# Attention and the shared expert of a DiT block in another order of work

## The edit

- FFN pass p runs beside window p + 1, not p + 2. Its `up` and `rank` run beside the second group's scores, the first half of its `down` beside the next exponentials, the second half in a new part, `open_window`, that begins the window after that.
- In window 0 the second group's scores run beside the first group's exponentials, and the weights are loaded and split there.
- A window's remaining values, denominators, residual, second norm and turned tokens are moved into `open_window`, beside that second half of `down`.
- The split operands go from SBUF to their stacked place in SBUF by 24 transfers per group (32 rows of 1 KB each), not to a DRAM buffer (1 transfer) and back (6 transfers).
- The last pass's `up` runs beside the second part of the routing; the waits of ScalarE and VectorE at the unit `experts` are gone; POOL's split of a weight block is cut into four instructions; constants and bias columns are made later.

```diff
+    def open_window(w):
+        b = 2 * w - 1
+        downs = [shared_down(w - 2, 1)] if w >= 2 else []
+        score = scores(2 * w * UNITS + EARLY, (2 * w + 1) * UNITS) if w < WINDOWS else iter(())
+        placed = [scatter(0, EARLY_GROUPS)] if w == WINDOWS else []
+        for _ in value_step(b * QT + QT - 1):
+            next(score, None)
...
+        earlier = [tokens(b - 1)]
+        chain = [average(b), norm2(b)]
+        n = 0
+        while chain:
+            n += 1
+            one_of(chain, 2)
+            one_of(downs, 2 if n < 8 else 1)
+            if n > 1:
+                one_of(earlier)
+            if n < 5:
+                next(score, None)
+            one_of(placed)
...
+        last, rows = [tokens(b)], [rows2(b)]
+        while last:
+            one_of(last)
+            one_of(rows)
+            one_of(downs, 2)
+        one_of(rows, 3)
+        one_of(downs, 99)
...
     def scores_and_up(w):
+        a = 2 * w
+        score = scores((a + 1) * UNITS, (a + 2) * UNITS)
+        rows = max_rows(a)
+        for n, _ in enumerate(shared_up(w - 1)):
+            if n >= 3:
+                next(rows, None)
+            next(score, None)
...
+    def exponentials_and_down(w):
+        downs = [shared_down(w - 1, 0)] if w else []
         for k, g in enumerate((2 * w, 2 * w + 1)):
...
             for i in range(UNITS):
                 add("exp", g, i)
+                next(score, None)
...
+                if i % 2:
+                    one_of(downs)
...
-    for w in range(WINDOWS):
-        p = w - 2
-        if p == 0:
-            for _ in weights:
-                pass
-        together(scores_and_up(w), shared_up(p) if p >= 0 else iter(()), 22 / 12)
-        together(exponentials_and_down(w), shared_down(p) if p >= 0 else iter(()), 1)
-    together(scores_and_up(WINDOWS), beside(shared_up(6), scatter(0, EARLY_GROUPS)), 1)
-    together(shared_down(6), route(1), 2)
+    exponentials_and_down(0)
+    for _ in weights:
+        pass
+    for w in range(1, WINDOWS):
+        open_window(w)
+        scores_and_up(w)
+        exponentials_and_down(w)
+    placed = open_window(WINDOWS)
+    routing = [route(1)]
+    for _ in shared_up(7):
+        one_of(routing, 2)
+        one_of(placed, 1)
+    one_of(routing, 99)
+    one_of(placed, 99)
     for _ in scatter(EARLY_GROUPS, GROUPS):
         pass
...
     add("experts")
     add("gather", 0)
-    for _ in shared_up(7):
-        pass
...
-                    dma(parts_dram[g % 2].rearrange("a p c -> p a c"), split[g % 2][:, :, :]).then_inc(s_parts, 16)
-                    sp.wait_ge(s_parts, 16 * (g + 1))
-                    for dst, parts in ((QS[s], (0, 1, 0)), (KS[s], (2, 2, 3))):
-                        for k, which in enumerate(parts):
-                            dma(dst[HD * k:HD * k + HD, :, :],
-                                parts_dram[g % 2, which].rearrange("(h p) c -> p h c", p=HD)).then_inc(s_stack[s], 16)
+                    for h in range(GH):
+                        for dst, parts in ((QS[s], (0, 1, 0)), (KS[s], (2, 2, 3))):
+                            for k, which in enumerate(parts):
+                                dma(dst[HD * k:HD * k + HD, h, :],
+                                    split[g % 2][HD * h:HD * h + HD, which, :]).then_inc(s_stack[s], 16)
...
-                elif kind == "experts":
-                    act.wait_ge(s_pv, GROUPS * QT)
-                    act.wait_ge(s_logit, GROUPS)
-                    act.wait_ge(s_xt, GROUPS)
-                    act.wait_ge(s_scatter, 16 * GROUPS * TOPK)
...
-                elif kind == "experts":
-                    dve.wait_ge(s_pv, GROUPS * QT)
-                    dve.wait_ge(s_scatter, 16 * GROUPS * TOPK)
```

More of the change, by code:

```diff
@@ L34 @@
 DROPPED = 1 << 14
+STACK = 6 * GH
 WIDE = RANK * 3
@@ L68, in value_step, with average @@
             yield
-    def finish(g):
+    def average(g):
         for q in range(QT):
@@ L77, in finish, with norm2 @@
         yield
-        for name, gaps in (("stats2", 1), ("aggr2", 1), ("rstd2", 4), ("norm2", 1), ("x2_hi", 1), ("x2_lo", 1)):
+    def norm2(g):
+        for name, gaps in (("stats2", 1), ("aggr2", 1), ("rstd2", 4), ("norm2", 1)):
             add(name, g)
@@ L81, in finish, with rows2 @@
                 yield
+    def rows2(g):
+        for name in ("x2_hi", "x2_lo"):
+            add(name, g)
+            yield
     def tokens(g):
@@ L97, in max_rows, with scores @@
             add("row", g, h)
+    def scores(first, last):
+        for n in range(first, last):
+            add("score", n // UNITS, n % UNITS)
+            yield
     def shared_weights():
-        add("w_load", 0)
-        add("w_load", 1)
-        yield
         for k in range(8):
@@ L107, in shared_weights @@
             yield
+        add("late_fills")
+        add("b2_parts")
         add("wd", E)
@@ L117, in shared_up, with shared_down @@
             yield
[L119 to L123, removed]
+    def shared_down(p, c):
+        for fb in range(FB):
+            add("down", p, c, fb)
             yield
-            add("y", p, c)
+        add("y", p, c)
     def route(part):
@@ L130, in route @@
             yield
-        for _ in range(12 if part == 0 else 2):
+        for _ in range(8 if part == 0 else 2):
             yield
@@ L142, in scatter @@
                 yield
-    def one_of(streams):
-        while streams and over(streams[0]):
-            streams.pop(0)
-    def scores_and_up(w):
-        values = [value_step((2 * w - 1) * QT + QT - 1)] if w else []
-        side = [finish(2 * w - 1)] if w else []
-        for k, g in enumerate((2 * w, 2 * w + 1)):
[L152 to L173, removed]
-                            pass
[L175 to L185, removed]
@@ L187, in exponentials_and_down, with one_of @@
-    def exponentials_and_down(w):
-        for k, g in enumerate((2 * w, 2 * w + 1)):
+    def one_of(streams, n=1):
+        for _ in range(n):
+            while streams and over(streams[0]):
+                streams.pop(0)
+    def open_window(w):
[5 more added lines that the diff above has]
+            next(score, None)
+        if w < WINDOWS:
+            add("turn_v", 2 * w)
+        earlier = [tokens(b - 1)]
[10 more added lines that the diff above has]
+            one_of(placed)
+        if w < WINDOWS:
+            add("turn_v", 2 * w + 1)
+            add("load", 2 * w + 2) if 2 * w + 2 < GROUPS else None
+        one_of(earlier, 9)
+        last, rows = [tokens(b)], [rows2(b)]
[5 more added lines that the diff above has]
+        one_of(downs, 99)
+        for _ in score:
+            pass
+        if w < WINDOWS:
+            add("parts", 2 * w)
+            if 2 * w + 3 < GROUPS:
+                add("load", 2 * w + 3)
+        return placed
@@ new lines, in scores_and_up @@
+    def scores_and_up(w):
+        a = 2 * w
[5 more added lines that the diff above has]
+            next(score, None)
+        for _ in score:
+            pass
+        add("parts", a + 1)
+    def exponentials_and_down(w):
+        downs = [shared_down(w - 1, 0)] if w else []
+        for k, g in enumerate((2 * w, 2 * w + 1)):
+            score = iter(())
@@ L189, in exponentials_and_down @@
             if k == 1:
-                side = [finish(g - 1)]
+                side = [average(g - 1), norm2(g - 1), rows2(g - 1)]
                 if w == WINDOWS - 1:
                     side.append(early)
+                elif w == 0:
+                    side.append(weights)
             elif w < WINDOWS - 1:
                 side = [prepare(n) for n in (g + 2, g + 3)]
+                if w == 0:
+                    score = scores(UNITS, 2 * UNITS)
             else:
@@ L201, in exponentials_and_down @@
                 add("exp", g, i)
-                if k == 0 and i >= 4:
+                next(score, None)
+                if k == 0 and w and i >= 4:
                     next(rows, None)
+                if w == 0 and k == 0 and i % 4 == 3:
+                    next(weights, None)
                 if i >= 4 * k:
-                    for _ in range(3 if k and i < 6 else 2):
-                        one_of(side)
+                    one_of(side, 3 if k and i < 6 else 2)
                 if g == GROUPS - 2:
@@ L216, in exponentials_and_down @@
                     one_of(values)
+            if k == 0 and w == 0:
+                add("parts", 1)
+                for _ in rows:
+                    pass
             while side:
                 one_of(side)
[L220 to L227, removed]
-            pass
+        one_of(downs, 99)
     def beside(*streams):
@@ L237, in work_order @@
     add("load", 1)
+    add("small")
+    add("w_load", 0)
     weights = shared_weights()
[L239 to L244, removed]
-    add("fills")
-    early = route(0)
-    for w in range(WINDOWS):
-        p = w - 2
-        if p == 0:
-            for _ in weights:
-                pass
```

(106 more changed lines are left out.)

## The computation

```python
# x, ctx: 8 x 256 x 512 float32; attention sees them as 4 batches of (8 heads x 64) x 512,
# the FFN as 2048 tokens of 512
def cross(q, k, v, k_length):          # q = layernorm(x), k = v = ctx
    s = SCALE * log(k_length)
    attn = softmax(s * einsum('bhdq,bhdk->bhqk', qh, kh))
    return einsum('bhqk,bhdk->bhdq', attn, vh)
x = x + cross(layernorm(x), ctx, ctx, itok)

xt = layernorm(x)                      # 2048 tokens
top_p, top_i = top_k(softmax(xt @ gate_w), 2)   # 8 experts, 320 places per expert and choice
for k in range(2):                     # tokens are put into their expert's places, in token order
    y = gelu(buf @ w1[e] + b1[e]) @ w2[e] + b2[e] + gelu(buf @ wd[e]) @ wu[e]
    out += gathered(y) * top_p
sh = gelu(xt @ sw1 + sb1) @ sw2 + sb2 + gelu(xt @ swd) @ swu   # shared expert, F = 2048
x = x + out + 0.2 * sh
```

## The kernel as it stood

| | |
|---|---|
| median of 3 runs | 1562.67 us (1562.64 to 1564.92) |
| profiled execution, its own time | 1561.68 us |
| its span | 1559.8 us |
| mean granted TensorE clock | 0.969 |
| busy PE / DVE / ACT / POOL | 1443.5 / 778.0 / 701.0 / 222.8 us |

### One profiled run, no edit

How to read it: one execution, slowest core, us unless ns; L and a number is a source line. 1 busy time by engine, 2 the same in 40 slices (tenths; PEclk the granted TensorE clock), 3 DMA queues, 4 the chain that set the end, 5 groups by cost and what they waited for, 6 DMA issues and landing times. The chain is left out here.

```text
span 1559.8 us, 27099 instructions
## 1 busy us (share of the span) xinstructions
PE 1443.5 (93%) x11352; PEld 1000.5 (64%) x11368; DVE 778.0 (50%) x1287; ACT 701.0 (45%) x1013; POOL 222.8 (14%) x195
## 2 busy tenths in 40 slices
PE   5868999999999999958999999999999999999992
PEld 1124445363636354535688888998888888888881
DVE  8688566483746474512462553626345262553600
ACT  3756646455555546421543434535344343434401
POOL 6131000000000000342100211102021120200101
PEclk9969999999999999979999999999999999999996
DMA  6432212213131310104342443536344352542302
GB/s 218 149 129 75 88 28 75 62 44 86 48 89 29 94 28 22 35 8 129 111 157 88 134 121 117 129 97 168 103 127 119 120 142 85 141 115 78 53 1 34
DMA packets 92059, 143.31 MB, mean 92 GB/s; under 512 B 15401, under 2 KB 36025, under 8 KB 91938
## 3 DMA queue, kind: packets, MB, share of 16 engines
q1 hardware_dynamic: 79650, 116.37, 23.0%
q0 software_dynamic: 12288, 25.21, 9.5%
HBM read 109.47 MB, written 32.06 MB: 91 GB/s over the span
## 5 line engine op out<-in xcount | busy, mean ns | idle before, releaser
L1481 PE MATMUL banks<-hidden,w2h 128*128 128x0 bf16 x2048 | 324.6, 276 | 0.0
L775 ACT ACTIVATE hidden<-banks,scales 128x512 f32<-128x512 f32 x256 | 172.6, 687 | 150.1 <-PE banks L1302 149.4
L1481 PEld LDWEIGHTS banks<-hidden,w2h 128*128 128x128 bf16 x2048 | 198.2, 98 | 29.3
L1481 PE MATMUL banks<-hidden,w2l 128*128 128x0 bf16 x1024 | 198.5, 275 | 0.0
L972 DVE TENSOR_REDUCE rowmax<-banks 128x1 f32<-128x512 f32 x256 | 169.6, 681 | 49.5 <-PE banks L1272 49.3
L1378 PE MATMUL banks<-w2h,hidden 128*128 128x512 bf16 x512 | 188.9, 387 | 0.0
L867 ACT ACTIVATE hf<-banks,b1cols 128x640 f32<-128x640 f32 x128 | 101.5, 793 | 182.0 <-PE banks L1456 181.3
L1096 DVE TENSOR_TENSOR w1l<-stage,w1h 128x2048 bf16<-128x2048 f32 x32 | 73.3, 2292 | 194.3 <-ACT w1h L843 194.3
L1456 PE MATMUL banks<-eth,w1l 128*128 128x0 bf16 x1024 | 135.9, 276 | 0.0
L1456 PE MATMUL banks<-eth,w1h 128*128 128x0 bf16 x1024 | 135.9, 276 | 0.0
L1456 PE MATMUL banks<-etl,w1h 128*128 128x0 bf16 x1024 | 135.9, 276 | 0.0
(11 more groups left out here) (167 smaller groups left out, 1981.7 us busy)
## 6 DMA issues: line engine op xcount, KB each, us to landing
stage<-in_L_ffn_w SPq DMA_DIRECT2D x64, 1024.0 KB, 5.4
split_parts<-hidden SPq DMA_DIRECT2D x16, 512.0 KB, 3.0
hidden<-in_L_ffn_sw SPq DMA_DIRECT2D x8, 1024.0 KB, 5.6
QS<-split_parts SPq DMA_DIRECT2D x48, 128.0 KB, 2.5
KS<-split_parts SPq DMA_DIRECT2D x48, 128.0 KB, 2.8
xin<-in_x SPq DMA_DIRECT2D x16, 256.0 KB, 2.8
cin<-in_ctx SPq DMA_DIRECT2D x16, 256.0 KB, 3.0
out_rows<-xin SPq DMA_DIRECT2D x16, 256.0 KB, 2.0
```

The lines of the kernel that those rows point to most:

```text
L775: ac.activation(prob[n % NPH], bank(score_bank[unit]), ACT.Exp, scale=scales[:, g // 2:g // 2 + 1]).then_inc(s_exp, 1)
L1481: issued = mm(half_of(bank(b0 + j)).shape_from_register(bank_cols(e, j)), w[:, fb, rows], half_of(a[:, fb, :], j).shape_from_register(slot ...
```

## Timing with the edit

The edit cost 1.7% of the run time.

The changed kernel takes 1591.16 us (median of 8 runs, 1586.19 to 1592.64) against 1564.51 us of the kernel before beside it: a ratio of 1.0169, 95% interval 1.0155 to 1.0183. It is slower by some 27 us. The profiled execution has a span of 1590.3 us.

A forecast was written before the change was run, and what follows sets the result against it. TensorE was taken to set the time once FFN work is mixed in, but not at the attention's two ends. Experts starting near 728 us, 48 us earlier, gave 1562.7 - 48 = 1515 us, range 1492 to 1542.

The forecast's parts named there:

- First FFN work at 85 us: End of the front: first FFN matmul at about 85 us, 56 us earlier, after one window with two overlapped groups.
- GpSimd's splitting of the weights (33 us): Window 0: its floor is the weights, POOL needing about 4.06 us per block, some 33 us for eight, beside 32 exponentials.
- the copies' issues: SyncE's queue: 24 small copies of each group's splits cost more issues, expected to matter only before the first scores.
- The stretch from the first FFN matmul to the last values: Middle: seven windows of 84 us instead of six, less one opening, so attention ends near 653 us.
- the feared idling of 10 us in each of eight openings: Window openings: a serial chain of denominators, norm and turn, covered only by half a down pass, might idle TensorE.
- The 20 us taken off for an opening: Middle: one opening of about 20 us subtracted from the seven windows of 84 us.
- The tail of 75 us: Attention's end to experts: the routing chain of 32 scatters, table and gather needs about 75 us; experts start near 728 us.
- its 22.6 us of ScalarE's waits: Behind the attention, before the change: ACT waits 22.6 us for other engines and 7.8 us for the scatters.
- The strongest way to the other side: Openings idle TensorE 10 us in eight windows, weights delay window 0 by 20 us: about 1575 us; chance of slower 0.06.

## Looking back

### Why the prediction was wrong

The forecast was 1515 us, faster; the kernel became slower, 1591.16 us, ratio 1.0169 (1.0155 to 1.0183). The main cause of the measured slowdown is the new way of the split operands: 24 small copies per group, each of which holds SyncE's in-order queue for about 0.62 us, 15.2 us per group. One store and six loads, the wait for the store included, took 5.7 us from first issue to last in the first group and 12.5 us in the second. Put alone into the old order of work, these copies made the kernel slower by 1.15% (0.92 to 1.38%), some 18 of the 27 us; taken out of the changed kernel, they gave back 14.5 us. The rest is the new order, which alone is slower by 0.72% (0.51 to 0.94%; the two don't add up exactly): it is not the gain that was forecast.

The sum of the forecast had three terms.

- **First FFN work at 85 us: wrong, 141.5 us.** This is the step that failed. The forecast let one window of two groups run before the first FFN matmul, bounded it by GpSimd's splitting of the weights (33 us) and said that the copies' issues would matter only before the first scores, so it put them at nothing. The copies cost 13.3 us of the miss of 56.5 us: with the old way of the splits the first FFN matmul came at 128.2 us. The weight loads cost 15.5 us more: with six of the eight loads left out as well it came at 112.7 us. ScalarE takes its work in order, and the rows of groups 0 and 1 (the row maxima that the exponentials need) stood behind weight splits that waited for loads, which stood behind the copies in the queue; TensorE waited 28.2 us in two pieces ahead of the exponentials (19.6 us with the old way of the splits, 5.2 us without the loads). The last 27.7 us are a mis-sized term: two groups' exponentials and the first opening are longer in series than the 85 us assumed. No run took them apart; in that last trace TensorE waited 16.0 us for VectorE's row maxima, 8.7 us of it while VectorE worked beside GpSimd's memsets and on constants that the change had moved there. GpSimd's splits weren't the floor: in that run they were done at 63.3 us.
- **The stretch from the first FFN matmul to the last values, 7 x 84 - 20 = 568 us: right,** 559.0 us. TensorE was busy 542.1 of the 560 us from 140 to 700 us, so the feared idling of 10 us in each of eight openings did not come. The 20 us taken off for an opening had no row behind them.
- **The tail of 75 us: too short, 106.5 us,** though it did fall from 130.6 us. The last pass's `up` tiles took 45 us; held back until they were done, the scatters let the same tiles through in 23 us. So the scatters that GpSimd issues meanwhile stretch the tiles. That was in the trace of the kernel before, too: the forecast named its 22.6 us of ScalarE's waits, as waits for other engines, and gave them no term in its 75 us. The second part of the routing went along with these tiles; issued at their head, it let the experts start 12.7 us earlier, 1.0094 against 1.0169. The tail was then still 94.4 us (699.9 to 794.3 us): 52 us from the first scatter to the gather and 41 us from there to the experts. So the chain itself is some 19 us longer than the 75 us, for which the forecast showed no sum, and no run took these apart.

The misses add up: 1515 + 56.5 - 9 + 31.5 = 1594 us. In terms of the order alone: a window that is moved from the two ends into the middle adds 53.2 us there (686.1 - 128.2 against 645.9 - 141.2 us), the tail gives 25.8 us back, and the front, which should have given the rest and more, only 13.0 us. A front without copies and six of the loads gives 28.5 us, and that kernel is a little faster than the kernel before (0.9975, 0.9964 to 0.9985). As the kernel before kept all its loads, this is no price of the order alone.

The strongest way to the other side that the forecast named had the weights holding window 0 back by 20 us, which is about what was measured for the loads, and 80 us of idling in the openings, which did not come. Its terms add up to 1515 + 80 + 20 = 1615 us, not to the 1575 us that it gave; that 1575 us lies nearer to the measured time than the forecast is luck.

### What to carry to other kernels

Count the issues on a queue, not only the bytes and the landing time, and ask what stands behind them in the same queue and in the same in-order engine: here a shorter way for the data delayed weights, and through them rows that had nothing to do with either. When a pipeline is started one stage earlier, size the new start by the longest in-order chain through all engines, each wait included, not by one engine's busy time. Whether another engine's queue would take the copies without this cost was not tried. A unit moved in a shared list moves only on engines that have something else to do; an independent engine needs a wait.

### What the runs showed of the hardware that was not expected

- An issue on SyncE's queue costs no less for a small transfer: 0.62 us for a copy of 32 KB (1.86 us for three), 0.43 us for a load of 256 KB. The Trainium skill, "DMA: Bandwidth & Descriptors", section "Issuing engines are not separate DMA queues", calls the time to start a transfer usually small beside the transfer itself; for these copies it isn't (0.62 us beside 1.8 us to landing), and the measurement decides.
- While GpSimd issues indirect scatters (0.98 us each, every 1.28 us), ScalarE waits up to 9.4 us between two activations of the tiles, with neither TensorE nor VectorE behind it. In the changed kernel the last such wait ends at 745.4 us, 2.9 us after the last of the 28 scatters; with the scatters held back no wait in the tiles was over 1.2 us.
- A normalisation on VectorE took 2.17 us beside GpSimd's memsets and 0.54 us elsewhere in the same kernel. VectorE in time, beside the memsets and in the tail, with the memsets between:

```profile
103.54 2.17 DVE L1056 TENSOR_SCALAR x<-xin,mv 128x512 f32<-128x512 f32 x1
...
103.63 3.82 POOL L727 MEMSET KS<- 32x2048 bf16 x2
...
708.16 0.54 DVE L1056 TENSOR_SCALAR x<-xin,mv 128x512 f32<-128x512 f32 x1
```

  The Trainium skill, "SBUF — State Buffer", section "Who interferes with whom", says that the two engines share a port pair that, when VectorE is in one of its two-port modes, one of them takes for a whole instruction while the other blocks, and that a tensor_scalar can enter such a mode. The rows agree with that, as the memsets run from 103.6 to 107.5 us, but none shows the mode.
